# Three GpSimd normalisation steps of an attention-and-FFN layer written as multiply and add, with new small scalar products and a new plan

## What was changed

`xb` and `x1b` computed (x - mean) * rstd with the mean from one tile and rstd from another. They now compute x * rstd + (-mean * rstd), with rstd and -mean * rstd in columns 0 and 1 of one tile. The second column is made by a new one-column GpSimd step (`n1`, `n3`) between the power and the wide step. `m2` becomes a one-column product by the mean and by -1. `m4`, one instruction with two scalars from different tiles, becomes two: a product, then an addition. `y` adds the (now negative) shift instead of subtracting it. The plan's table gets `n1` and `n3` (230 ns) and 540 ns for `m4` instead of 220; the lengths of `xb`, `x1b` and `y` in it stay, and the plan is made anew from the table.

```diff
+        "n3": ("POOL", 1, 230, 280, tiles, lambda g: (("r3", g), old("x1b", g - 2))),
-        "x1b": ("POOL", 1, 1200, 1250, tiles, lambda g: (("r3", g), old("x1d", g - 2))),
+        "x1b": ("POOL", 1, 1200, 1250, tiles, lambda g: (("n3", g), old("x1d", g - 2))),
...
+        "n1": ("POOL", 3, 230, 280, tiles, lambda g: (("r1", g), old("xb", g - 2))),
-        "xb": ("POOL", 3, 1200, 1250, tiles, lambda g: (("r1", g), old("xtd", g - 2))),
+        "xb": ("POOL", 3, 1200, 1250, tiles, lambda g: (("n1", g), old("xtd", g - 2))),
         "m2": ("POOL", 4, 220, 270, tiles, lambda g: (("r2", g), old("y", g - 2))),
-        "m4": ("POOL", 4, 220, 270, tiles, lambda g: (("r4", g), ("m2", g), old("y", g - 2))),
+        "m4": ("POOL", 4, 540, 600, tiles, lambda g: (("r4", g), ("m2", g), old("y", g - 2))),
...
-        rs1 = [sb(f"rs1{k}", [128, 1], F32) for k in range(2)]
+        rs1 = [sb(f"rs1{k}", [128, 2], F32) for k in range(2)]
...
-        rs3 = [sb(f"rs3{k}", [128, 1], F32) for k in range(2)]
+        rs3 = [sb(f"rs3{k}", [128, 2], F32) for k in range(2)]
...
-        shift = [sb(f"shift{k}", [128, 2], F32) for k in range(2)]
+        shift = [sb(f"shift{k}", [128, 3], F32) for k in range(2)]
...
-                    p.tensor_scalar(out=xb[g % 2][:, 0:1023], in0=xf[g % X_BUFS][:, 0:1023], scalar1=mv1[g % 2][:, 0:1],
-                                    scalar2=rs1[g % 2][:], op0=ALU.subtract, op1=ALU.mult).then_inc(g_xb, 1)
+                    p.tensor_scalar(out=xb[g % 2][:, 0:1023], in0=xf[g % X_BUFS][:, 0:1023], scalar1=rs1[g % 2][:, 0:1],
+                                    scalar2=rs1[g % 2][:, 1:2], op0=ALU.mult, op1=ALU.add).then_inc(g_xb, 1)
...
+                elif name == "n1":
+                    if unmet(g_r1, g + 1):
+                        p.wait_ge(g_r1, g + 1)
+                    if unmet(g_xb, g - 1):
+                        p.wait_ge(g_xb, g - 1)
+                    p.tensor_scalar(out=rs1[g % 2][:, 1:2], in0=rs1[g % 2][:, 0:1], scalar1=mv1[g % 2][:, 0:1], scalar2=-1.0,
+                                    op0=ALU.mult, op1=ALU.mult).then_inc(g_n1, 1)
+                elif name == "n3":
...
+                    p.tensor_scalar(out=rs3[g % 2][:, 1:2], in0=rs3[g % 2][:, 0:1], scalar1=mv3[g % 2][:, 0:1], scalar2=-1.0,
+                                    op0=ALU.mult, op1=ALU.mult).then_inc(g_n3, 1)
...
-                    p.tensor_tensor(out=shift[g % 2][:, 0:1], in0=mv2[g % 2][:, 0:1], in1=rs2[g % 2][:],
-                                    op=ALU.mult).then_inc(g_n2, 1)
+                    p.tensor_scalar(out=shift[g % 2][:, 0:1], in0=rs2[g % 2][:], scalar1=mv2[g % 2][:, 0:1], scalar2=-1.0,
+                                    op0=ALU.mult, op1=ALU.mult).then_inc(g_n2, 1)
...
+                    p.tensor_scalar(out=shift[g % 2][:, 1:2], in0=rs4[g % 2][:], scalar1=mv4[g % 2][:, 0:1], scalar2=-1.0,
+                                    op0=ALU.mult, op1=ALU.mult).then_inc(g_m4, 1)
+                    if unmet(g_m4, g + 1):
+                        p.wait_ge(g_m4, g + 1)
...
-                    p.tensor_scalar(out=shift[g % 2][:, 1:2], in0=mv4[g % 2][:, 0:1], scalar1=rs4[g % 2][:],
-                                    scalar2=shift[g % 2][:, 0:1], op0=ALU.mult, op1=ALU.add).then_inc(g_n4, 1)
+                    p.tensor_tensor(out=shift[g % 2][:, 2:3], in0=shift[g % 2][:, 1:2], in1=shift[g % 2][:, 0:1],
+                                    op=ALU.add).then_inc(g_n4, 1)
...
-                    p.tensor_scalar(out=x1f[g % X1_BUFS][:], in0=x1f[g % X1_BUFS][:], scalar1=shift[g % 2][:, 1:2], scalar2=1.0,
-                                    op0=ALU.subtract, op1=ALU.mult).then_inc(g_y, 1)
+                    p.tensor_scalar(out=x1f[g % X1_BUFS][:], in0=x1f[g % X1_BUFS][:], scalar1=shift[g % 2][:, 2:3], scalar2=1.0,
+                                    op0=ALU.add, op1=ALU.mult).then_inc(g_y, 1)
...
-                    p.tensor_scalar(out=x1b[g % 2][:, 0:1023], in0=x1f[g % X1_BUFS][:, 0:1023], scalar1=mv3[g % 2][:, 0:1],
-                                    scalar2=rs3[g % 2][:], op0=ALU.subtract, op1=ALU.mult).then_inc(g_x1b, 1)
+                    p.tensor_scalar(out=x1b[g % 2][:, 0:1023], in0=x1f[g % X1_BUFS][:, 0:1023], scalar1=rs3[g % 2][:, 0:1],
+                                    scalar2=rs3[g % 2][:, 1:2], op0=ALU.mult, op1=ALU.add).then_inc(g_x1b, 1)
```

More of the change, by code:

```diff
@@ L573, in build_nc @@
         a_e, a_sq = sem("act_exp"), sem("act_square")
-        g_r1, g_r2, g_r3, g_r4, g_bound = (sem(n) for n in (
-            "pool_rstd1", "pool_rstd2", "pool_rstd3", "pool_rstd4", "pool_bound"))
+        g_r1, g_r2, g_r3, g_r4, g_n1, g_n3, g_m4, g_bound = (sem(n) for n in (
+            "pool_rstd1", "pool_rstd2", "pool_rstd3", "pool_rstd4", "pool_nmr1", "pool_nmr3", "pool_nmr4", "pool_bound"))
         g_xb, g_rot, g_mask, g_n2, g_x1b, g_n4, g_y = (sem(n) for n in (
@@ L1065, in _ @@
                 if name == "xb":
-                    if unmet(g_r1, g + 1):
-                        p.wait_ge(g_r1, g + 1)
+                    if unmet(g_n1, g + 1):
+                        p.wait_ge(g_n1, g + 1)
                     if unmet(s_xt[g % 2], 16 * (g // 2)):
                         p.wait_ge(s_xt[g % 2], 16 * (g // 2))
-                    p.tensor_scalar(out=xb[g % 2][:, 0:1023], in0=xf[g % X_BUFS][:, 0:1023], scalar1=mv1[g % 2][:, 0:1],
-                                    scalar2=rs1[g % 2][:], op0=ALU.subtract, op1=ALU.mult).then_inc(g_xb, 1)
+                    p.tensor_scalar(out=xb[g % 2][:, 0:1023], in0=xf[g % X_BUFS][:, 0:1023], scalar1=rs1[g % 2][:, 0:1],
+                                    scalar2=rs1[g % 2][:, 1:2], op0=ALU.mult, op1=ALU.add).then_inc(g_xb, 1)
                 elif name == "rotp":
@@ L1100, in _ @@
                                     compare_op=ALU.is_ge, fill=zero, base=0, channel_multiplier=-1).then_inc(g_mask, 1)
+                elif name == "n1":
[6 more added lines that the diff above has]
+                elif name == "n3":
+                    if unmet(g_r3, g + 1):
+                        p.wait_ge(g_r3, g + 1)
+                    if unmet(g_x1b, g - 1):
+                        p.wait_ge(g_x1b, g - 1)
+                    p.tensor_scalar(out=rs3[g % 2][:, 1:2], in0=rs3[g % 2][:, 0:1], scalar1=mv3[g % 2][:, 0:1], scalar2=-1.0,
+                                    op0=ALU.mult, op1=ALU.mult).then_inc(g_n3, 1)
                 elif name == "r2":
@@ L1113, in _ @@
                         p.wait_ge(g_x1b, g - 1)
-                    p.tensor_tensor(out=rs3[g % 2][:], in0=ve[:, 2:3], in1=power[:, 0:1], op=ALU.pow).then_inc(g_r3, 1)
+                    p.tensor_tensor(out=rs3[g % 2][:, 0:1], in0=ve[:, 2:3], in1=power[:, 0:1], op=ALU.pow).then_inc(g_r3, 1)
                 elif name == "r4":
@@ L1127, in _ @@
                         p.wait_ge(g_xb, g - 1)
-                    p.tensor_tensor(out=rs1[g % 2][:], in0=ve[:, 0:1], in1=power[:, 0:1], op=ALU.pow).then_inc(g_r1, 1)
+                    p.tensor_tensor(out=rs1[g % 2][:, 0:1], in0=ve[:, 0:1], in1=power[:, 0:1], op=ALU.pow).then_inc(g_r1, 1)
                 elif name == "bsq":
@@ L1144, in _ @@
                         p.wait_ge(g_r4, g + 1)
+                    if unmet(g_y, g - 1):
+                        p.wait_ge(g_y, g - 1)
+                    p.tensor_scalar(out=shift[g % 2][:, 1:2], in0=rs4[g % 2][:], scalar1=mv4[g % 2][:, 0:1], scalar2=-1.0,
+                                    op0=ALU.mult, op1=ALU.mult).then_inc(g_m4, 1)
+                    if unmet(g_m4, g + 1):
+                        p.wait_ge(g_m4, g + 1)
                     if unmet(g_n2, g + 1):
                         p.wait_ge(g_n2, g + 1)
-                    if unmet(g_y, g - 1):
-                        p.wait_ge(g_y, g - 1)
-                    p.tensor_scalar(out=shift[g % 2][:, 1:2], in0=mv4[g % 2][:, 0:1], scalar1=rs4[g % 2][:],
-                                    scalar2=shift[g % 2][:, 0:1], op0=ALU.mult, op1=ALU.add).then_inc(g_n4, 1)
+                    p.tensor_tensor(out=shift[g % 2][:, 2:3], in0=shift[g % 2][:, 1:2], in1=shift[g % 2][:, 0:1],
+                                    op=ALU.add).then_inc(g_n4, 1)
                 elif name == "y":
@@ L1155, in _ @@
                         p.wait_ge(g_n4, g + 1)
-                    p.tensor_scalar(out=x1f[g % X1_BUFS][:], in0=x1f[g % X1_BUFS][:], scalar1=shift[g % 2][:, 1:2], scalar2=1.0,
-                                    op0=ALU.subtract, op1=ALU.mult).then_inc(g_y, 1)
+                    p.tensor_scalar(out=x1f[g % X1_BUFS][:], in0=x1f[g % X1_BUFS][:], scalar1=shift[g % 2][:, 2:3], scalar2=1.0,
+                                    op0=ALU.add, op1=ALU.mult).then_inc(g_y, 1)
                 elif name == "x1b":
-                    if unmet(g_r3, g + 1):
-                        p.wait_ge(g_r3, g + 1)
+                    if unmet(g_n3, g + 1):
+                        p.wait_ge(g_n3, g + 1)
                     if unmet(s_x1t[g % 2], 16 * (g // 2)):
```

(4 more changed lines are left out.)

## What the kernel has to compute

```python
def layernorm(x, eps=1e-5):
    return (x - mean(x)) / sqrt(var(x) + eps)

# attention: 16 heads of 64, 4 key/value heads, causal
h = layernorm(x)
q, k, v = h @ Wq + bq, h @ Wk + bk, h @ Wv + bv
q, k = rotary(q), rotary(k)
a = softmax(causal(q @ k.T / 8)) @ v
x1 = x + layernorm(a @ Wo + bo)
# FFN: one complex linear layer, its 512x512 weights unfolded from two small factors
y = x1 + layernorm(complex_linear(layernorm(x1)) + bias)
```

## Baseline

| | before |
|---|---|
| median time (3 runs) | 1142.6 us (1142.49 to 1144.79) |
| profiled execution, its own time | 1143.26 us |
| its span, slowest core (the 8 cores) | 1141.0 us (1133.4 to 1141.0) |
| mean granted TensorE clock, by core | 0.881 to 0.890 |
| TensorE matmul busy | 842.5 us, 74% |
| GpSimd busy | 733.0 us, 64%, 657 instructions |
| ScalarE busy | 634.3 us, 56% |
| VectorE busy | 603.9 us, 53% |
| chain that ended last, by engine | PE 34%, POOL 20%, issue 17%, ACT 10%, DVE 9%, DMA 8% |

### One profiled run, no edit

The page is one execution under the profiler, slowest core; times in us unless marked ns, Lnnn a source line. Parts: engine busy times, 40 slices in busy tenths (PEclk is TensorE's granted clock), DMA queues, the critical chain, the costliest instruction groups (busy, mean ns, idle before and its releaser), DMA issues.

```text
span 1141.0 us, 23053 instructions; the slowest of 8 cores (1133.4 to 1141.0 us)
## 1 busy us (share of the span) xinstructions
PE 842.5 (74%) x7318; PEld 413.5 (36%) x7426; DVE 603.9 (53%) x1344; ACT 634.3 (56%) x681; POOL 733.0 (64%) x657
## 2 busy tenths in 40 slices
PE   1068697787887988987885867677796999777751
PEld 1023243343433444544432423233343444334330
DVE  6156766473566455643436665647374665433232
ACT  1005445475736777877944244465555887776820
POOL 6068787857678677564656785867769776623323
PEclk9988798897999899998887979789798999987876
DMA  9914324323323322222223232223223231210110
GB/s 170 163 34 79 77 70 85 79 67 67 73 72 87 59 68 66 68 59 45 61 52 90 61 86 59 75 69 86 50 83 81 72 70 43 49 38 11 38 28 28
DMA packets 158981, 77.57 MB, mean 68 GB/s; under 512 B 145872, under 2 KB 149104, under 8 KB 158864
## 3 DMA queue, kind: packets, MB, share of 16 engines
q1 hardware_dynamic: 154128, 69.89, 26.4%
q0 software_dynamic: 4736, 6.21, 3.6%
HBM read 29.33 MB, written 16.78 MB: 40 GB/s over the span
## 4 chain that ended last, share of the span: by engine, by line
PE 34%; POOL 20%; issue 17%; ACT 10%; DVE 9%; DMA 8%; POOLq 1%; SPq 0%; DVEq 0%; ACTq 0%; another core or an unknown queue 0%
PE dn_ps L642 21%; ACT e_s L1027 9%; PE s_ps L700 7%; PE dn_ps L721 6%; POOL x1b L1163 5%; POOL rot L1091 4%; DMA xf<-x 4%; POOL xb L1070 3%; DMA x1t<-x1b 3%; DVE st L772 2%; POOL e_s L1099 2%; POOL x1f L1156 1%; DVE pb L835 1%; POOL rs L1114 1%; ACT sqs L1009 1%
## 5 line engine op out<-in xcount | busy, mean ns | idle before, releaser
L1027 ACT ACTIVATE e_s<-s_ps,cbias 128x1024 bf16<-128x1024 f32 x544 | 579.0, 1111 | 288.8 <-PE s_ps L700 281.5
L721 PE MATMUL dn_ps<-v_s,e_s 128*128 128x65 bf16 x4352 | 238.4, 200 | 104.4 <-POOL e_s L1099 76.3
L721 PEld LDWEIGHTS dn_ps<-v_s,e_s 128*128 128x128 bf16 x4352 | 207.7, 102 | 250.3 <-issue 201.1
L642 PE MATMUL dn_ps<-wqkv_s,xt_s 128*128 128x512 bf16 x722 | 200.4, 402 | 57.2 <-DVE wqkv_s L788 49.6
L700 PE MATMUL s_ps<-qt_s,kt_s 64*128 64x512 bf16 x1088 | 221.2, 417 | 25.3 <-ACT e_s L1027 24.3
L642 PE MATMUL dn_ps<-wffn_s,x1t 128*128 128x512 bf16 x479 | 157.4, 444 | 42.2 <-DMA x1t<-x1b 38.4
L642 PE MATMUL dn_ps<-wo_s,ctxt 128*128 128x512 bf16 x484 | 141.5, 402 | 12.6 <-DMA ctxt<-ctxs 8.6
L951 DVE COPY fo<-dn_ps 128x512 f32<-128x512 f32 x64 | 44.2, 691 | 162.8 <-PE dn_ps L642 155.3
L1163 POOL TENSOR_SCALAR x1b<-x1f,mv,rs 128x1023 bf16<-128x1023 f32 x32 | 123.8, 3868 | 7.0 <-POOL rs L1114 6.6
L1070 POOL TENSOR_SCALAR xb<-xf,mv,rs 128x1023 bf16<-128x1023 f32 x32 | 122.3, 3822 | 4.7 <-POOL rs L1128 4.3
L1156 POOL TENSOR_SCALAR x1f<-x1f,shift 128x1024 f32<-128x1024 f32 x32 | 118.9, 3715 | 7.6 <-DVE x1f L976 4.4
(11 more groups left out here) (59 smaller groups left out, 646.7 us busy)
## 6 DMA issues: line engine op xcount, KB each, us to landing
xf<-x SPq DMA_DIRECT2D x32, 512.0 KB, 3.6
y<-x1f SPq DMA_DIRECT2D x32, 512.0 KB, 2.7
wqkv_s<-wqkv POOLq DMA_DIRECT2D x6, 512.0 KB, 21.7
wo_s<-wo POOLq DMA_DIRECT2D x2, 1024.0 KB, 40.1
bob<-bo POOLq DMA_DIRECT2D x1, 512.0 KB, 29.6
xt_s<-xb SPq DMA_TRANSPOSE x32, 3.1
kt_s<-rot SPq DMA_TRANSPOSE x32, 2.3
qt_s<-rot SPq DMA_TRANSPOSE x32, 3.1
```

The source lines that it names most:

```text
L642: mm = t.matmul(f32_of(job), src[rows, m * 128:(m + 1) * 128], w[rows, m * width + nb * 512:m * width + (nb + 1) * 512], start=start, stop ...
L721: mm = t.matmul(ps[:, o + h * 65:o + (h + 1) * 65], esb[:, es + h * 128:es + (h + 1) * 128], vsb[:, at:at + 65], start=(idx == 0 and h == ...
L1027: a.activation(out=bass.AP(esb, ea, [[E_WIDTH, 128], [eb - ea, 2], [1, 512]]), in_=bass.AP(ps, o, [[2048, 128], [512, 2], [1, 512]]), func ...
```

## Timing with the edit

The edit saved 12.6% of the run time.

| | before | after |
|---|---|---|
| median (3 runs) | 1142.6 us | 998.81 us (998.29 to 998.85) |
| ratio, 95% interval | | 0.8735 (0.8715 to 0.8755) |
| span of the slowest core | 1141.0 us | 995.8 us |
| TensorE busy; rest of the span | 842.5; 298.5 us | 825.5; 170.3 us |
| GpSimd busy | 733.0 us | 523.2 us |

What follows compares the result with a forecast made beforehand. No engine was taken as full; a chain hopping between TensorE, ScalarE and GpSimd set the end. Wide steps gain 65 us, new steps return about 5: 1142.6 - 60 = 1082.6, rounded to 1082 us, range 1045 to 1146.

Steps and rivals of the forecast that it cites:

- The new form runs at the fast rate: Wide GpSimd steps: the new form costs about 1.4 us, so each loses about 2.4 us, 230 us of GpSimd time.
- Two ways of working: In GpSimd: one with a dear start and about 3 ns a column (old operand form), one costing about 1.4 us.
- Subtraction is to blame for the shift step: GpSimd's output shift, 3715 ns: as slow with one scalar and a constant, so subtraction was blamed.
- Small new steps: GpSimd one-column steps: new ones and split add 24 us, the 910 ns step returns 21; about 5 us on the chain.
- The wide steps are worth their share of the chain, 65 us: Three wide GpSimd steps hold 9% of the chain, about 103 us; times 2.4 / 3.8 this gives 65 us.
- More than the chain's share may come back: GpSimd queue: with a fast form, masks, powers and rotary steps behind wide ones start earlier; no size given.
- The other side: GpSimd: new form as slow as old, 24 to 87 us work added, a fifth on the chain; about 1152 us; slower 0.18.

## Looking back

### Why the direction was right and the size wrong

The main cause of the measured outcome: GpSimd's wide steps had been three times as long as the fixed order of all engines assumed, and the new operand forms made them as short as assumed. Of the 144.5 us (1142.6 to 998.1), about 24 us are what the shorter steps bring in an order that fits the long ones, 107 us are the misfit between order and lengths, and 14 us the new order. This is one way to share it out, taken from three comparisons: the new forms in the old order brought 131 us, in an order made for the measured long lengths only 24 us (131 - 24 = 107), and going from the old to the new order with the new forms 14 us. Each is good to about 5 us; by the bare medians instead of the ratios they are 128, 29 and 16 us, and the misfit 99 us. The other way round points to the same: the old instructions, the wide ones as slow and GpSimd as busy as before (730.3 against 733.0 us), took 1017.9 us (ratio 0.8870), 129 us less, once the plan was given their measured lengths. Of that, 9 to 22 us is a better order in itself, as short steps gained that much from it too.

The steps of the forecast, one by one:

1. *The new form runs at the fast rate.* Right: 3868, 3822 and 3715 ns became 1209, 1207 and 1117 ns. The 1.4 us taken from the mask's rate was a little high, so the wide steps lost 252 us and not 230.
2. *Two ways of working, one with a dear start that the one-column instruction of 910 ns, with its two scalars from different tiles, also shows.* Half wrong. The slow rate exists, but the 910 ns are no sign of it: before, that instruction took 338 ns at its shortest and 1265 in the median; the plain one-column product at the same place after, with one scalar column and a constant, took 259 and 996 ns. So most of the 910 ns is not due to the two scalars; what it is due to was not tried.
3. *Subtraction is to blame for the shift step.* Right, and shown: with nothing but that step's first operation (and the sign of its scalar) put back it took 3708 ns instead of 1117. For the normalising steps, too, the operations decide and not the neighbouring scalars: multiply and add with scalars from two tiles took 1213 ns, subtract and multiply with scalars side by side 3813 ns.
4. *Small new steps cost 24 us of GpSimd, the split of the 910 ns step gives 21 back, and some 5 us lie on the chain.* The price was about right for the two new columns (294 and 284 ns), but nothing came back: the split step now takes 812 and 305 ns, and the other product went from 245 to 616 ns. Together the one-column products and sums grew from 36.9 to 74.0 us, by 37 and not by 3. With the wide steps left slow, these steps and the new order cost 13 us (1155.7 us). This term was mis-sized too, but the other way, and is small beside the next.
5. *The wide steps are worth their share of the chain, 65 us.* This is the step that failed; the same forms brought 131 us in the unchanged order. The chain follows one release at each step. In one stretch it ran through a VectorE step, 0.81 us of "issue" and the mask, while a 3.83 us `x1b` was what the masks stood behind, and TensorE idled 2.45 us. In that stretch the time is booked as "issue" and as the mask, and none of it as `x1b`; over the whole span "issue" fell from 17% to 11%, and how much of it hid wide steps was not worked out. The sign of it was in the waits: TensorE waited 76.3 us for masks of 0.7 us each, and GpSimd spent about 35 us of that on wide steps. That wait shrank to 11.8 us after, and to 12.6 us with the slow steps in a fitting order, where masks still stood behind wide steps but TensorE had other products to do meanwhile. The shift step, with 1% of the chain, was worth 41 us when made slow alone in the new order, and `x1b` alone about 57 us (1055.35 us, in one execution).
6. *More than the chain's share may come back, as masks, powers and rotary steps start earlier.* This caveat was the main effect and was given no number in the sum. The bound on it, TensorE's busy time of 842.5 us, was far off: it left 298.5 us of the span. That the range missed the result follows from this and the step before.
7. *The other side: new form as slow as the old, 1152 us.* The form was fast, so this did not come about; with the old forms and the extra one-column steps in the new order the ratio was 1.0115, thus 1155.7 us, near that price.

Where the order fitted, the chain's share did not understate them: with the long steps in the order made for them it gave the wide steps 5% of 1015.8 us, 51 us, times (3.8 - 1.2) / 3.8 is 35 us, and shortening them brought 24 us.

What stays open: which of the displaced steps (mask, powers, rotary) carries how much of the misfit (with the order unchanged, TensorE's wait for the mask fell by 54.7 of the 131 us); what part of the gain is the granted clock, 0.881 before and 0.917 after; and what the normalising of x alone is worth, which was not tried.

### What to carry to other kernels

Where a plan fixes the order on every engine, compare each length in its table with the mean in the profile first: here steps three times as long as planned cost about twice what their share of the chain said (131 against 65 us), and correcting the table alone brought 129 us. A short instruction that other engines wait for in sum far longer than it runs (76.3 us for masks of 0.7 us) may stand behind something in its engine's queue; look in the timeline at what that engine ran during the wait, and not at the chain alone. And a length given too long did no harm here: short steps in the order made for long ones took 989.1 us, a little less than in the order of the kernel after (998.8 us), which was made for short ones.

### What the runs showed of the hardware

The rate of a wide GpSimd tensor-scalar instruction depends on its operations, by a factor of three. On 128x1024 f32 with one scalar column and a constant, add then multiply took 1117 to 1120 ns and subtract then multiply 3708 to 3715 ns, as means of the runs. On 128x1023 f32 to bf16 with two scalar columns, multiply then add took 1207 to 1310 ns (1207 side by side and 1213 in two tiles, in the same order of the engines), and subtract then multiply 3811 to 3868 ns, also in both ways. Adding a negated scalar is thus a cheap way to subtract: the column for it cost about 0.3 us.

On this the Trainium skill, GPSIMD Engine Reference, section 4.1 (Engine selection), says of elementwise add, multiply and max on GpSimd that "1-input is roughly line-rate". The traces agree for multiply-add and add-multiply (1.1 to 1.2 ns a column in the kernel after). Subtract-multiply ran at a third of that (3.6 to 3.8 ns a column).

One-column GpSimd products are not uniform: the same product took 259 ns at its shortest, 996 in the median and 1358 at most in the kernel after. What sets the long ones apart was not tried.
